# A fused conditional norm, gated feed-forward and ternary down product on one core: four weight blocks turned before unit 0, and the row sums, casts and magnitude sums of groups 0 and 1 placed anew

## The chip, the cores and the metric

One core of a Trainium2 chip runs the kernel. The metric is the device time of the program in microseconds. One further execution was profiled; every view shown below is of that one.

## The reference

x is 64 x 128 x 512, cond 64 x 128, norm_w 512 x 128, up_w 4096 x 512, down_w 512 x 2048, all float32.

```
scale = cond @ norm_w.T + 1.0
ms = mean(x * x, axis=-1, keepdims=True)
h = x * (scale[:, None, :] * rsqrt(ms + 1e-6))
val, gate = split(h @ up_w.T, 2, axis=-1)
h = val * gelu(gate)                          # exact gelu
hq = round(h * 127 / max|h| per row), back in units of h
wq = ternary(down_w * 1 / mean|down_w|), back in units of down_w
out = hq @ wq.T + x
```

## The kernel before

The 64 x 128 rows of x go in G = 16 groups of 4 batches (512 rows). In a group the up product is done in NU = 8 units of 256 value and 256 gate columns. A unit is one level of a Strassen-like scheme: seven products V1, V2, T2, T3, T1, T4, G2 instead of eight, each of weight block times a combination of x (A11, A12, S2, S3, S1, A22, S4). Each operand is split in a high and a low float16 half, and a product is 12 matmuls of 128 x 256 (high x high, high x low, low x high). `unit` on TensorE issues the seven; its waits are the bank's last reader, the operand halves (`ready_operand`, group 0 by lo0_ready) and the weight block (`ready_block` in group 0, wlo_ready; later ws_loaded for the five blocks that don't stay in SBUF). After eight units come the quantisation and `down` of the group before, 64 matmuls of 128 x 512.

Each of the five engines has an order written out by hand, and works through it strictly in order; semaphores join them. SyncE issues every DMA, transposes too, from one queue.

Group 0 also prepares the weights, in eight chunks c. For each: SyncE loads two halves of `stage` (load_stage), ScalarE sums rows' magnitudes (sum_rows), VectorE makes power-of-two scales (row_scales) and scales the value half, GpSimd scales the gate half (scale_gate) and makes blocks T3, T1, T2, T4 (make_t); TensorE turns each of seven blocks with four transposes through the identity (turn_weights, order W_ORDER = V1, V2, T3, T1, T2, T4, G2), through four PSUM banks in rotation; ScalarE casts the high half (weight_high), VectorE subtracts for the low half (weight_low), and SyncE stores the five blocks that don't stay to DRAM (store_weights). In unit u the turns of chunk u + 1 stand one behind each product. The rest of ScalarE's and VectorE's work per unit is the same in all groups: copies of products 1, 6, 7 out of PSUM (copy_p1, copy_u2, copy_p7), sums (value1, gate2, value2), gelu2 and gelu1, the gated products glu2 and glu1 into h, magnitude and a running maximum (max_step).

The next group's x is loaded in two halves (load_x), squared (square_pair), scaled by GpSimd's rms and VectorE's scale_tile, split in halves by ScalarE (high_rows, high_sums) and GpSimd (split_rows, split_sums), and turned by two DMA transposes from SyncE (turn_first, turn_sums).

The ternary down weights need the mean of |down_w|: four tiles of 1 MB go to `rawsum`, ScalarE sums each (sum_magnitudes, asum), TensorE adds over partitions (asum1), VectorE makes wrecip. In group 1 the four tiles are loaded a second time to `raw` (two slots), rounded (add_round), clipped (clip_down) and turned by four DMA transposes in units 4 to 7, each waiting for its tile; down(0) needs all four.

Of the kernel before, what the change touches and what calls it, by code (L numbers as in the profile page):

```python
# [40 lines left out]
def bass_bitlinear_glu_kernel(  # L41
# [30 lines left out]
    with ExitStack() as ctx:  # L72
# [65 lines left out]
        raw = stage_flat.rearrange("p (s f) -> p s f", s=2)  # L138
# [27 lines left out]
        raw_loaded = [sem("raw_loaded0"), sem("raw_loaded1")]  # L166
# [20 lines left out]
        lo0_ready = sem("lo0_ready")  # L187
        wsum1_ready = sem("wsum1_ready")
# [117 lines left out]
        def _(sp):  # L306
# [106 lines left out]


            for u in range(NU):
                load_weights(NU + u, u)
                if u == 0:
                    sp.wait_ge(wT_ready, 7 * NU)
                    for t in range(2):
                        sp.dma_start(raw[:, t, :], downw_t[t]).then_inc(raw_loaded[t], 16)  # L420
                if u == 1:
                    load_residual(0)
                if u == 3:
                    turn_first(2, 0, 0)
                if u >= 4:
                    t = u - 4
                    sp.wait_ge(vb_ready, t + 1)
# [3 lines left out]
                    dst = tern[:, :].rearrange("p (k d) -> p k d", k=NF)[:, :, t * P:(t + 1) * P]  # L431
# [907 lines left out]
```

## Time and profile before

| | |
|---|---|
| median of 3 runs | 1533.14 us (1532.29 to 1535.07) |
| profiled execution, its own time | 1530.69 us |
| its span, first to last instruction | 1528.9 us |
| TensorE matmul busy | 1463.4 us, 96% of the span |
| VectorE, ScalarE, GpSimd busy | 996.9, 707.7, 325.7 us |
| mean granted clock of TensorE | 0.984 |

The busy shares are means over stages of different kind; the rows in the section after the next say which stage each is of. A time in a timeline is counted from the start of the span. PE is TensorE's matmuls, PEld its weight loads, DVE VectorE, ACT ScalarE, POOL GpSimd, SPq SyncE's queue of DMA issues. A matmul group's duration reaches past the start of the next one, since matmuls are pipelined.

### The profile page before, as it was taken

The page shows a single profiled execution, that of the slowest core. Times are in us where ns is not written, and L with a number is a line of the kernel's source. Part 1 is how long each engine was busy: PE and PEld are TensorE (multiplying, and loading weights), DVE is VectorE, ACT ScalarE, POOL GpSimd, SP SyncE. Part 2 cuts the span into 40 slices and gives each one's busy share as a digit, 9 for nine tenths or more (in the row PEclk, how much of TensorE's full clock was granted, in tenths as well). Part 3 has the DMA queues.
Part 4 walks back from the last instruction along what each step waited for, and adds up shares of the span by engine and source line. Part 5 has one row for each costly group of instructions (what it writes and reads, how often), then busy time and mean ns, then how long its engine had stood idle before and what let it go on. Part 6 is the DMA issues. An engine that isn't in the chain of part 4 may idle for free.

```text
span 1528.9 us, 30630 instructions
## 1 busy us (share of the span) xinstructions
PE 1463.4 (96%) x12164; PEld 1204.6 (79%) x12164; DVE 996.9 (65%) x1352; ACT 707.7 (46%) x1149; POOL 325.7 (21%) x386
## 2 busy tenths in 40 slices
PE   5887798999999999999999999999999999999998
PEld 3876685887878788787878888787888878787883
DVE  5766476675667666675766666576676657576565
ACT  5766454453535345353435534343553535354342
POOL 3564012111222212112121201212120121222000
PEclk8999898999999999999999999999999999999999
DMA  5347976757556565666656475665647666555623
GB/s 172 129 161 225 282 220 139 218 181 203 183 155 181 172 202 177 193 185 184 175 161 216 148 198 181 186 175 165 209 149 210 192 177 187 156 192 158 198 104 83
DMA packets 175972, 274.57 MB, mean 180 GB/s; under 512 B 125296, under 2 KB 125872, under 8 KB 158448
## 3 DMA queue, kind: packets, MB, share of 16 engines
q1 hardware_dynamic: 175856, 272.83, 59.6%
q8 instruction: 96, 1.57, 0.4%
q14 instruction: 20, 0.16, 0.0%
HBM read 215.78 MB, written 27.39 MB: 159 GB/s over the span
## 4 chain that ended last, share of the span: by engine, by line
issue 59%; PE 23%; POOL 11%; DVE 3%; DMA 2%; ACT 2%; SPq 0%; POOLq 0%; DVEq 0%; ACTq 0%
PE banks L1121 17%; PE banks L1238 4%; POOL xs L524 3%; POOL ssum L516 1%; POOL ssum L518 1%; DMA hT<-xs 1%; POOL ssum L508 1%; POOL rstd L475 1%; POOL xs L514 1%; PE banks L1095 1%; ACT tern L601 1%; POOL ssum L509 1%; DMA wwin<-ws_scratch 1%; PE banks L1297 0%; DVE wwin L802 0%
## 5 line engine op out<-in xcount | busy, mean ns | idle before, releaser
L1121 PE MATMUL banks<-hT,wwin 128*128 128x256 f16 x7680 | 871.9, 274 | 32.4 <-ACT ta L616 19.0
L1121 PEld LDWEIGHTS banks<-hT,wwin 128*128 128x128 f16 x7680 | 753.0, 98 | 127.5 <-issue 22.1
L1121 PE MATMUL banks<-hT,wres 128*128 128x256 f16 x3072 | 362.4, 275 | 3.1 <-DMA hT<-xs 3.1
L1121 PEld LDWEIGHTS banks<-hT,wres 128*128 128x128 f16 x3072 | 302.9, 99 | 43.0 <-issue 3.3
L823 DVE TENSOR_TENSOR tcd<-banks,tcd 128x512 f32<-128x512 f32 x128 | 88.4, 691 | 216.6 <-PE banks L1121 216.6
L1238 PE MATMUL banks<-tern,q 128*128 128x512 bf16 x960 | 214.5, 379 | 0.0
L853 DVE TENSOR_TENSOR runmax<-tcd,runmax 128x1024 f32<-128x1024 f32 x112 | 139.6, 1246 | 106.1 <-ACT tcd L642 106.1
L1238 PEld LDWEIGHTS banks<-tern,q 128*128 128x128 bf16 x960 | 94.0, 98 | 103.3
L616 ACT COPY ta<-banks 128x512 f32<-128x512 f32 x128 | 75.0, 586 | 216.8 <-PE banks L1121 216.8
L651 ACT ACTIVATE tcd<-tcd,unscale 128x512 f32<-128x512 f32 x128 | 92.4, 722 | 140.3 <-DVE tcd L823 138.8
L862 DVE TENSOR_TENSOR h<-h,banks 128x1024 f32<-128x1024 f32 x128 | 154.8, 1211 | 0.0
L659 ACT ACTIVATE tcd<-banks,unscale 128x512 f32<-128x512 f32 x128 | 87.9, 687 | 139.1 <-PE banks L1121 138.8
L642 ACT ACTIVATE tcd<-h 128x1024 f32<-128x1024 f32 x112 | 118.7, 1060 | 25.9 <-DVE h L843 25.9
L622 ACT COPY tb<-banks 128x512 f32<-128x512 f32 x128 | 74.6, 583 | 109.8 <-PE banks L1121 109.8
L837 DVE SCALAR_TENSOR_TENSOR h<-tb,unscale,tcd 128x512 f32<-128x512 f32 x128 | 103.2, 807 | 27.4 <-ACT tcd L651 11.7
L647 ACT COPY tcd<-banks 128x512 f32<-128x512 f32 x128 | 75.0, 586 | 98.3 <-PE banks L1121 91.2
L469 POOL TENSOR_TENSOR msq<-ssq,rms_consts 128x2 f32<-128x2 f32 x32 | 7.4, 230 | 506.8 <-ACT ssum L564 506.8
L843 DVE SCALAR_TENSOR_TENSOR h<-ta,unscale,tcd 128x512 f32<-128x512 f32 x128 | 104.9, 820 | 4.7 <-ACT tcd L659 0.9
L818 DVE TENSOR_TENSOR ta<-banks,ta 128x512 f32<-128x512 f32 x128 | 87.7, 685 | 28.4 <-PE banks L1121 14.7
L524 POOL TENSOR_TENSOR xs<-ssum,xs 128x512 f16<-128x512 f32 x60 | 69.9, 1186 | 163.3 <-ACT xs L585 163.3
L895 DVE SCALAR_TENSOR_TENSOR xres<-banks,ctok,xres 128x512 f32<-128x512 f32 x64 | 47.7, 749 | 79.4 <-PE banks L1238 75.5
L828 DVE TENSOR_TENSOR tb<-banks,tb 128x512 f32<-128x512 f32 x128 | 87.6, 684 | 9.3 <-PE banks L1121 9.3
(108 smaller groups left out, 846.9 us busy)
## 6 DMA issues: line engine op xcount, KB each, us to landing
wwin<-ws_scratch SPq DMA_DIRECT2D x120, 1280.0 KB, 5.7
xres<-in_x_dram SPq DMA_DIRECT2D x68, 256.0 KB, 7.1
out_dram<-xres SPq DMA_DIRECT2D x128, 128.0 KB, 2.4
xin<-in_x_dram SPq DMA_DIRECT2D x60, 256.0 KB, 4.0
ws_scratch<-wwin SPq DMA_DIRECT2D x8, 1280.0 KB, 7.7
stage<-in_L_cond_up_w_dram SPq DMA_DIRECT2D x16, 512.0 KB, 4.5
sc<-scale_scratch SPq DMA_DIRECT2D x60, 128.0 KB, 3.8
q<-in_L_cond_down_w_dram SPq DMA_DIRECT2D x4, 1024.0 KB, 7.4
```

The source lines that it names most:

```text
L524: pool.tensor_tensor(xs[:, 2 * i:2 * i + 2, 1, :], ssum[:, 2 * i:2 * i + 2, :], xs[:, 2 * i:2 * i + 2, 0, :], ALU.subtract).then_inc(lo_re ...
L642: act.activation(dst, src, ACT.Abs).then_inc(abs_ready, 1)
L651: act.activation(tc, tc, ACT.Gelu, scale=unscale[:, u, 1:2]).then_inc(gelu2_ready, 1)
L659: act.activation(td, f_ps[u % 2], ACT.Gelu, scale=unscale[:, u, 1:2]).then_inc(gelu1_ready, 1)
L818: dve.tensor_tensor(t, v_ps, t, ALU.add).then_inc(val1_ready, 1)
L823: dve.tensor_tensor(tc, f_ps[u % 2], tc, ALU.add).then_inc(gate2_ready, 1)
L837: dve.scalar_tensor_tensor(out=h_half(u, 1), in0=two(tb[:, :]), scalar=unscale[:, u, 0:1], in1=two(tc), op0=ALU.mult, op1=ALU.mult).then_i ...
L843: dve.scalar_tensor_tensor(out=h_half(u, 0), in0=two(ta[:, u % 2, :]), scalar=unscale[:, u, 0:1], in1=two(td), op0=ALU.mult, op1=ALU.mult) ...
L853: dve.tensor_tensor(rm, tcd[:, :, :], rm, ALU.max).then_inc(maxstep, 1)
L862: dve.tensor_tensor(two(h_pair(u)), two(h_pair(u)), stat_ps.unsqueeze(1).to_broadcast([P, 2, NT]), ALU.mult).then_inc(hscaled, 1)
L1121: last = pe.matmul(ps[:, jj * TH:(jj + 1) * TH], wtile(u, w, w_part, jj, k), hT[:, par, a, a_part, k, :], start=fresh and first, stop=jj = ...
L1238: last = pe.matmul(down_ps[i % 2], q[:, k * NT + i * P:k * NT + (i + 1) * P], tern[:, k * D:(k + 1) * D], start=k == 0, stop=k == NF - 1)
```

## The change

- Start: the two first turns of x stand before the scale's small matmul; turn_weights(0, 0..3) waits for all of x, and blocks 4 to 6 of chunk 0 are turned behind the first and second product of unit 0. VectorE makes the four sums of x first; their high halves are cast in one go (his0_ready), and their low halves move from VectorE to GpSimd (los0_ready).
- The turns of chunks 1 and 2 are spread by a list over units 0 and 1: three of chunk 1 in unit 0; four of chunk 1 and all seven of chunk 2 in unit 1. ScalarE's and VectorE's orders for these units are written out one by one.
- Units 2 to 7: sum_rows in two halves at different places, output_scale behind gelu1, row_scales behind glu2; square_pair(1, 1) a unit earlier, high_rows and high_sums, split_rows and split_sums of group 1 a unit earlier, turn_first and turn_sums with them.
- Magnitude sums: one in unit 6 and three in unit 7 (two and two before); asum1 and its matmul go from after unit 7 and behind V1 to VectorE's first unit of group 1 and behind T3; weight_mean behind value2.
- Raw down tiles: three slots, the third in rawsum; loads at the start of group 1 and in unit 2; rounding and clipping in units 1, 2, 3, 5 (2 to 5 and 3 to 6 before); down transposes in units 2, 3, 4, 6 (4 to 7 before).

```diff
-        raw = stage_flat.rearrange("p (s f) -> p s f", s=2)
+        raw = [stage_flat[:, 0:FF], stage_flat[:, FF:2 * FF], rawsum[:, 1, :]]
...
 SyncE, group 0 and 1
             for c in range(NU):
+                if c in (2, 6):
+                    turn_first(1, c // 4, 1)
+                if c in (3, 7):
+                    turn_sums(1, c // 4, 1)
+                    load_x(1 + c // 7, 1 - c // 7)
                 if c + 3 < NU:
                     sp.wait_ge(wT_ready, 7 * (c + 2))
                     load_stage(c + 3)
-                if c in (4, 6):
-                    for t in range(2):
-                        if c == 6:
-                            sp.wait_ge(asum_ready, t + 1)
-                        sp.dma_start(rawsum[:, t, :], downw_t[c - 4 + t]).then_inc(rawsum_loaded[t], 16)
-                if c in (3, 7):
-                    turn_first(1, c // 4, 1)
-                if c == 4:
-                    turn_sums(1, 0, 1)
-                    load_x(1, 1)
+                if c in (4, 5):
+                    sp.dma_start(rawsum[:, c - 4, :], downw_t[c - 4]).then_inc(rawsum_loaded[c - 4], 16)
+                if c == 6:
+                    sp.wait_ge(asum_ready, 1)
+                    sp.dma_start(rawsum[:, 0, :], downw_t[2]).then_inc(rawsum_loaded[0], 16)
                 if c + 1 < NU:
                     store_weights(c + 1)
+            sp.wait_ge(asum_ready, 2)
+            sp.dma_start(rawsum[:, 1, :], downw_t[3]).then_inc(rawsum_loaded[1], 16)
...
             load_weights(NU - 1, NU - 1)
-            turn_sums(1, 1, 1)
-            load_x(2, 0)
...
+            sp.wait_ge(asum_ready, KD)
+            sp.wait_ge(wT_ready, 7 * NU)
+            load_raw(0)
             for u in range(NU):
                 load_weights(NU + u, u)
                 if u == 0:
-                    sp.wait_ge(wT_ready, 7 * NU)
-                    for t in range(2):
-                        sp.dma_start(raw[:, t, :], downw_t[t]).then_inc(raw_loaded[t], 16)
-                if u == 1:
+                    load_raw(1)
+                    load_raw(2)
+                if u in (2, 3, 4):
+                    turn_down(u - 2)
+                if u == 2:
+                    load_raw(3)
                     load_residual(0)
...
-                if u >= 4:
-                    t = u - 4
-                    sp.wait_ge(vb_ready, t + 1)
-                    if t < 2:
-                        sp.dma_start(raw[:, t, :], downw_t[t + 2]).then_inc(raw_loaded[t], 16)
-                    sp.wait_ge(vmin_ready, t + 1)
-                    ...
-                    sp.dma_start_transpose(dst, vb).then_inc(down_turned, 16)
...
+                if u == 6:
+                    turn_down(3)
...
 ScalarE, units 0 and 1, and the loop from unit 2 on
+            copy_p1(0, 0)
+            copy_u2(0, 0)
+            copy_p7(0, 0)
+            weight_high(1, 0)
+            gelu2(0, 0)
+            weight_high(1, 1)
+            gelu1(0, 0)
+            sum_rows(2, 0)
+            sum_rows(2, 1)
+            weight_high(1, 2)
             square_pair(1, 0)
+            copy_p1(1, 1)
+            weight_high(1, 3)
+            weight_high(1, 4)
...
-                if c + 2 < NU:
-                    sum_rows(c + 2)
+                if c == 7:
+                    sum_magnitudes(2)
                 if more:
                     weight_high(c + 1, 3)
+                if c + 2 < NU:
+                    sum_rows(c + 2, 0)
+                if more:
                     weight_high(c + 1, 4)
                 gelu2(c, c)
+                if c == 4:
+                    square_pair(1, 1)
+                if c + 2 < NU:
+                    sum_rows(c + 2, 1)
...
                 if c in (2, 6):
-                    high_rows(1, c // 4)
-                if c in (3, 7):
                     high_sums(1, c // 4)
...
+                if c == 6:
+                    sum_magnitudes(0)
+                if c == 7:
+                    sum_magnitudes(3)
...
 VectorE, unit 0 and 1
+            value1(0, 0)
+            gate2(0, 0)
+            weight_low(1, 0)
+            value2(0, 0)
+            weight_low(1, 1)
+            glu2(0, 0, False)
+            glu1(0, 0)
+            row_scales(2)
+            weight_low(1, 2)
+            scale_tile(1, 0, 0)
+            scale_tile(1, 0, 1)
+
+            weight_low(1, 3)
+            weight_low(1, 4)
...
 TensorE
+            def turns(u, k):
+
+                if u == 0:
+                    return (((0, 4),), ((0, 5), (0, 6)), (), ((1, 0),), ((1, 1),), (), ((1, 2),))[k]
+                if u == 1:
+                    return (((1, 3),), ((1, 4), (1, 5)), ((1, 6),), ((2, 0),), ((2, 1),), ((2, 2), (2, 3)),
+                            ((2, 4), (2, 5), (2, 6)))[k]
+                return ((u + 1, k),) if u + 1 < NU else ()
...
-            for i in range(7):
+            pe.wait_ge(hs_ready, TG)
+            for i in range(4):
                 turn_weights(0, i)
```

## Rows read from the trace of the kernel before

**Rows 1.** Busy time by stage; columns: stretch, its length, then each engine's busy time (instructions):
```profile
30.84:60.98 30.14, 26.29 (x225) 22.97 (x224) 21.19 (x41) 23.45 (x45) 16.35 (x14) 0.94 0.42 158
171.00:256.00 85.00, 74.32 (x648) 63.98 (x647) 57.68 (x76) 43.91 (x68) 11.82 (x17) 0.94 0.79 221
270.40:1507.00 1236.60, 1233.36 (x10418) 1020.91 (x10417) 814.99 (x1076) 546.30 (x880) 226.92 (x286) 1.00 0.59 179
```

**Rows 2.** TensorE's timeline in group 0; columns: start, duration, instruction, [idle before <-releaser]:
```profile
30.84 2.76 PE L1121 MATMUL banks<-hT,wres 128*128 128x256 f16 x12
...
36.23 1.47 PE L1121 MATMUL banks<-hT,wres 128*128 128x256 f16 x12
37.54 0.60 PE L1095 MATMUL banks<-ident,stage 128*128 128x128 f32 x4
37.98 1.47 PE L1121 MATMUL banks<-hT,wwin 128*128 128x256 f16 x12
...
47.73 1.47 PE L1121 MATMUL banks<-hT,wres 128*128 128x256 f16 x12
...
59.24 1.47 PE L1121 MATMUL banks<-hT,wwin 128*128 128x256 f16 x12 [0.86 <-DVE tcd L823]
...
60.98 1.47 PE L1121 MATMUL banks<-hT,wres 128*128 128x256 f16 x12
...
99.31 2.72 PE L1121 MATMUL banks<-hT,wwin 128*128 128x256 f16 x12 [4.89 <-ACT ta L616]
...
125.47 1.47 PE L1121 MATMUL banks<-hT,wres 128*128 128x256 f16 x12
```

**Rows 3.** TensorE's timeline from the end of group 0 to down(0):
```profile
146.33 8.38 PE L1121 MATMUL banks<-hT,wwin 128*128 128x256 f16 x60 [3.38 <-ACT ta L616]
157.76 2.72 PE L1121 MATMUL banks<-hT,wres 128*128 128x256 f16 x12 [3.05 <-DMA hT<-xs]
165.63 0.59 PE L1150 MATMUL banks<-asum,ones 128*128 128x1 f32 x2 [5.15 <-DVE asum L1007]
...
168.60 2.54 PE L1121 MATMUL banks<-hT,wwin 128*128 128x256 f16 x12
...
220.17 7.01 PE L1121 MATMUL banks<-hT,wwin 128*128 128x256 f16 x60 [2.83 <-ACT ta L616]
...
236.72 9.49 PE L1121 MATMUL banks<-hT,wwin 128*128 128x256 f16 x60 [6.92 <-ACT ta L616]
...
255.71 4.48 PE L1238 MATMUL banks<-tern,q 128*128 128x512 bf16 x20
```

**Rows 4.** ScalarE's timeline in unit 6 of group 1:
```profile
232.73 1.15 ACT L671 ACTIVATE stage<-stage,wrecip 128x1024 f32<-128x1024 f32 x1 [8.40 <-DMA stage<-in_L_cond_down_w_dram]
```

**Rows 5.** Timeline of SyncE's queue, two transposes (duration: time to issue):
```profile
146.59 7.13 SPq L335 DMA_TRANSPOSE hT<-xs  x1
...
222.15 10.20 SPq L432 DMA_TRANSPOSE tern<-tmpw  x1
```

**Rows 6.** VectorE by line, 16 to 157.76 us; columns: instruction xcount, busy us, mean ns, idle:
```profile
L802 DVE TENSOR_TENSOR wwin<-banks,wwin 128x512 f16<-128x512 f32 x40 | 27.2, 683 | 15.5 <-ACT wwin L610 15.5
...
L963 DVE TENSOR_TENSOR h<-h 128x512 f32<-128x512 f32 x1 | 1.7, 1675 | 0.0
...
L966 DVE TENSOR_TENSOR h<-h 128x512 f32<-128x512 f32 x1 | 0.7, 674 | 0.0
```

**Rows 7.** ScalarE by line, 16 to 157.76 us:
```profile
L610 ACT CAST wwin<-banks 128x512 f16<-128x512 f32 x40 | 22.3, 581 | 1.8 <-PE banks L1095 1.2 <-DMA ws_scratch<-wwin 0.5
L601 ACT ACTIVATE tern<-stage 128x1024 bf16<-128x1024 f32 x14 | 14.8, 1059 | 0.2
...
L664 ACT ACTIVATE q<-q 128x2048 f32<-128x2048 f32 x2 | 3.8, 1912 | 0.0
```

**Rows 8.** GpSimd by line, 16 to 157.76 us:
```profile
L482 POOL TENSOR_TENSOR stage<-stage,winv 128x1024 f32<-128x1024 f32 x8 | 15.2, 1895 | 48.3 <-DVE stage L797 48.3
```

**Rows 9.** DMA issues: count, KB each, median us to landing:
```profile
stage<-in_L_cond_up_w_dram SPq DMA_DIRECT2D x16, 512.0 KB, 4.5
```

More of the change, by code:

```diff
@@ L690, in _ @@
             weight_high(0, 1)
-            for i, k in enumerate((S3, S1, S2, S4)):
-                act.wait_ge(s0_ready, i + 1)
-                act.copy(hT[:, 0, k, 0, :, :], sf[:, i, :, :]).then_inc(hi0_ready, 1)
+            act.wait_ge(s0_ready, 4)
+            for k in (S2, S3, S1, S4):
+                act.copy(hT[:, 0, k, 0, :, :], sf[:, k - S3, :, :]).then_inc(his0_ready, 1)
             for i in range(2, 7):
                 weight_high(0, i)
-            sum_rows(1)
+            sum_rows(1, 0)
+            sum_rows(1, 1)
             output_scale(1)
-            square_pair(1, 0)
-            for c in range(NU):
+            copy_p1(0, 0)
[8 more added lines that the diff above has]
+            weight_high(1, 2)
+            square_pair(1, 0)
+            copy_p1(1, 1)
+            weight_high(1, 3)
+            weight_high(1, 4)
+            magnitude(0, 0)
+            weight_high(1, 5)
+            copy_u2(1, 1)
+            weight_high(1, 6)
+            output_scale(2)
+            copy_p7(0, 1)
+            weight_high(2, 0)
+            sum_rows(3, 0)
+            gelu2(1, 1)
+            weight_high(2, 1)
+            sum_rows(3, 1)
+            weight_high(2, 2)
+            weight_high(2, 3)
+            gelu1(0, 1)
+            for i in range(4, 7):
+                weight_high(2, i)
+            output_scale(3)
+            high_rows(1, 0)
+            for c in range(2, NU):
                 more = c + 1 < NU
                 copy_p1(c, c)
-                if c > 0:
-                    magnitude(0, c - 1)
+                if c == 7:
+                    sum_magnitudes(1)
+                magnitude(0, c - 1)
                 if more:
@@ L997, in _ @@
                 value2(c, c)
+                glu2(c, c, False)
+                if c + 2 < NU:
+                    row_scales(c + 2)
+                if c == 5:
+                    scale_tile(1, 1, 0)
+                    scale_tile(1, 1, 1)
                 if more:
                     weight_low(c + 1, 5)
-                glu2(c, c, False)
-                if more:
                     weight_low(c + 1, 6)
@@ L1005, in _ @@
             fold_max(0)
-            dve.wait_ge(asum_ready, KD)
-            dve.tensor_reduce(asum1[:, :], asum[:, :], AX_X, ALU.add).then_inc(asum1_ready, 1)
             def tile_of_unit(g, u):
@@ L1023, in _ @@
                 if u == 0:
-                    weight_mean()
+                    dve.wait_ge(asum_ready, KD)
+                    dve.tensor_reduce(asum1[:, :], asum[:, :], AX_X, ALU.add).then_inc(asum1_ready, 1)
                     token_scales(0)
@@ L1140, in unit, with turn_behind @@
                 ps = f_ps[u % 2]
-                if not isinstance(n, int) or n > 1:
+                def turn_behind(k):
+                    if preparing:
+                        for c, i in turns(u, k):
+                            turn_weights(c, i)
+                if n > 1:
                     pe.wait_ge(gelu1_ready, n - 1)
@@ L1147, in unit @@
                 product(ps, u, V1, A11, par, True).then_inc(p1_ready, 1)
-                if special and u == 0:
-                    pe.wait_ge(asum1_ready, 1)
-                    pe.matmul(down_ps[0][:, 0:1], ones[:, :], asum1[:, :], start=True, stop=True).then_inc(wsum_ready, 1)
-                if preparing and u < NU - 1:
-                    turn_weights(u + 1, 0)
-                if not isinstance(n, int) or n > 0:
+                turn_behind(0)
+                if n > 0:
                     pe.wait_ge(val1_ready, n)
@@ L1173, in unit @@
                     turn_max(0)
-                if preparing and u < NU - 1:
-                    turn_weights(u + 1, 2)
-                if not isinstance(n, int) or n > 0:
+                turn_behind(2)
+                if n > 0:
                     pe.wait_ge(val2_ready, n)
@@ L1183, in unit @@
                 product(g_ps, u, T3, S3, par, True).then_inc(p7_ready, 1)
-                if preparing and u < NU - 1:
-                    turn_weights(u + 1, 3)
+                if special and u == 0:
+                    pe.wait_ge(asum1_ready, 1)
+                    pe.matmul(down_ps[0][:, 0:1], ones[:, :], asum1[:, :], start=True, stop=True).then_inc(wsum_ready, 1)
+                turn_behind(3)
                 if u == 0:
@@ L1257, in _, with turn_x @@
             turn(stat_ps[0:1, 0:NBATCH], smax[0:NBATCH, :], ident[0:NBATCH, 0:NBATCH]).then_inc(smaxT_ready, 1)
-            pe.wait_ge(sone_ready, 3)
-            pe.matmul(stat_ps[:, 0:1], ones[0:1, :], sone[0:1, 1:2], start=True, stop=True).then_inc(spow_mm, 1)
-            for m in range(TG):
+            def turn_x(m):
                 pe.wait_ge(xn_ready, m + 1)
```

140 lines of the change are left out of this document (79 added, 61 removed).

## The prediction

> **What bounds the kernel now.** I read the busy time by stage first [rows 1]. From 270.4 us on, TensorE is busy in 1233.4 of 1236.6 us at full clock: groups 2 to 15 can give nothing, and the change doesn't touch them. Everything it can move lies before 270.4 us. There TensorE is busy in 26.3 of 30.1 us and in 74.3 of 85 us of the two stretches shown.
>
> Then TensorE's timeline. Two pieces repeat: a product of 12 matmuls comes every 37.54 - 36.23 = 1.31 us, and four turns of a weight block take 37.98 - 37.54 = 0.44 us [rows 2]. So a unit of seven products is 9.17 us, and a unit of group 0 that also turns the next unit's seven blocks is 9.17 + 7 x 0.44 = 12.2 us. The trace has 16.9 us for unit 0 (30.84 to 47.73), 13.25 us for unit 1 and, after 60.98, dearer ones: in each, 0.86 us of waiting for the gate's sum (59.24), in unit 4 4.89 us for a copy (99.31) [rows 2]. After a wait of over 3 us the next product takes about 2.7 us where 1.47 us is normal, at half clock, and the turn behind it doubles too: a restart costs some 1.6 us beside the wait. In the stretch between the groups there are waits of 3.38, 3.05 and 5.15 us, and late in group 1 of 2.83 and 6.92 us [rows 3]. The last two are put down to the copy of product 1, but ScalarE was itself held there, 8.40 us by a raw down tile that had not landed [rows 4], and the third product waits for its weight window as well. What holds both is SyncE's queue: issuing a transpose takes 7.13 us behind a store and a load in flight, 10.20 us behind a raw load, and the next window is only asked for afterwards [rows 5].
>
> **The change, part by part.** I carry the marks through in order. A1 to A7 below are my times for the changed kernel; durations that no row stands for (a gelu 0.7, a square 0.7, a copy or scales 0.5) are read from the same timelines.
>
> *Start.* V1's first product needs only four turned blocks and the low half of A11. The four sums of x now stand ahead of these on VectorE, at 19.1 us, while GpSimd still makes unit 0's T blocks (until 24.7 us). Such a sum took 1.675 us beside GpSimd and 0.674 us without it [rows 6]: a VectorE instruction with two SBUF operands waits until GpSimd's current one ends. Alternating with GpSimd's steps of some 1.3 us, the fourth sum ends at 26.0 us (21.9 us if nothing were held). One low half 0.6 and one weight low half 0.68 later V1 starts: A1 = 27.3 us, 3.5 us earlier than now [rows 2]. The Trainium skill, page "SBUF — State Buffer", section "SBUF: two separate sides", calls the shared port pair an exclusive lock, held for a whole instruction, for a VectorE operation with two SBUF inputs beside a GpSimd one. This case's rows agree (1.675 against 0.674 us). By the lock T2 of unit 0 comes at 37.2 us, without it 4 us earlier.
>
> *Unit 0.* V1 (restart, 2.6), three turns and V2 end at 32.8 us. T2 needs p1_copied, and ScalarE's copy now stands behind weight_high(0, 2..6), both halves of sum_rows(1) and output_scale(1). The last turned block reaches it at 32.9; casts to 33.5, two row sums of 1.06 + 0.19 less overlap = 1.2 us each to 35.9 [rows 7], scales 0.5, output_scale and copy 0.8: T2 at 37.2, now 37.98 [rows 2]. TensorE has been idle 4.4 us, so it restarts cold: 2.6 + about 0.3 extra in T3. Then T3, T1, T4, G2 at 1.31 and three turns of 0.44: V1 of unit 1 at A2 = 46.7 us (now 47.73). But only three of unit 1's seven blocks are turned by then; now all seven are.
>
> *Unit 1.* T2's block is turned only behind V2, and its low half stands on VectorE behind scale_tile(1, 0, ..), which waits for GpSimd's rms of the pair, which waits for square_pair on ScalarE. ScalarE: gelu1 to 47.1, two row sums to 49.4, a cast to 50.0, two squares to 51.4; GpSimd's three steps to 52.7; two scale_tiles of 0.75 (up to 1.9 more if scale_gate(2), 1.895 us [rows 8], goes first); two weight_lows of 0.68 [rows 6]: T2 at 55.4 to 57, taken as 56; TensorE stood ready at 50.6. That is 5.4 us, and a cold restart. Next is the load of stage 3: it is issued when block (1, 6) is turned, at 59.4, and 4.5 us is the median landing [rows 9], so sum_rows(3, 0) starts at 64.0, gelu2 and sum_rows(3, 1) end at 67.6 and weight_high(2, 2) at 68.1. VectorE's low of it is behind row_scales(3) and value2, at 70.0, and turning (2, 6) waits for that (its bank). V1 of unit 2: A3 = 70.5 us, where now it is 60.98 [rows 2]. Ends: 60.7 us if no wait appears, 72 us.
>
> *Units 2 to 5.* Here the halves of sum_rows stand apart, row_scales is behind glu2, output_scale behind gelu1: gate2's operand is then ready 0.5 us before G2, and the 0.86 us goes. I get 12.55 us for each of units 2 to 4 (0.3 for row_scales and the running maximum, which takes 1.6 us beside GpSimd). high_sums(1, 0) finds its transpose landed, because split_rows is one chunk earlier: the 4.89 us goes too. square_pair(1, 1) in chunk 4 delays row_scales(6) by 1.4 us: unit 5 is 13.8. V1 of unit 6: A4 = 70.5 + 3 x 12.5 + 13.8 = 121.9 us (now 125.47 [rows 2]). Ends 48.9 and 55 us for the four.
>
> *Unit 6 to T2 of group 1.* GpSimd has split_rows(1, 1) done at A4 + 12.6; the transpose is free of other transfers and lands at +16.5; high_sums to +17.6; sum_magnitudes(0), 1.9 + 0.2 [rows 7], to +19.7; only then copy_p1(7), so T2 of unit 7 waits 4 us (now 3.38 [rows 3]) and restarts cold; unit 7 ends at +28.3. SyncE: asum_ready 1 at +19.7, third down tile, store 7, then the transpose, held some 6 us for them (the row has 7.13 [rows 5]), x and scale rows 2.5, last tile at +29.6, landed at +35.5; sum_magnitudes(3), magnitude(0, 7), copy_p1 of 1.9 + 0.2, 1.0 and 0.5: +39.2. The weight window, issued at +30.3 behind 1.8 MB, lands at about +38. So T2 of group 1 comes at A5 = 161.1 us (now 168.60, which is 43.1 behind unit 6's start). The 5.15 us for asum isn't simply removed [rows 3]: the matmul moves behind T3, but ScalarE still has the sums ahead of the copy, and V2 merely runs before the wait. Ends: 33.5 (nothing held) and 43.1.
>
> *Rest of group 1.* T2 cold, the turns, T3, T1, T4, G2: 8.9 us, A6 = 170.0. Seven units 64.2 us. Down tiles 0 to 2 are asked for before unit 0 ends, so add_round never waits and the transposes of u = 2 to 4 lie behind a window or a residual, not right behind their own raw tile. They hold SyncE 3 to 7 us; windows are asked for at most 4.7 us late, against about 6 us of slack (11.8 us from ask to need, 5.8 us to land). Each add_round and clip_down lies beside products; in unit 2 VectorE's 10.0 us overruns 9.17. For that and the copy wait of unit 1 I add 1.2 us: down(0) at A7 = 235.4 us, now 255.71 [rows 3]. Ends: 73.1 us from A5 on, and 87.1 as now.
>
> Sum, after against now: start -3.5; unit 0 19.4 for 16.9, +2.5; unit 1 23.8 for 13.25, +10.5; units 2 to 5 51.4 for 64.5, -13.1; unit 6 to T2 of group 1 39.2 for 43.1, -3.9; from there to down(0) 74.3 for 87.1, -12.8. Together -20.3 us. The profiled span of 1528.9 becomes 1508.6, its execution 1530.69 becomes 1510.4; the median of the runs is 2.45 us above that execution, so **1512.8 us**, 1.3% less.
>
> **The rivals.** (a) The hand-placed first units mesh better than my chain: unit 1 costs 14 us instead of 23.8. For it: ScalarE and VectorE are busy only some 23 and 21 of 30 us there [rows 1]; against: T2 needs a block turned just before it. 1503 us. (b) Group 1's late waits stay, since the transposes still stand in a queue with more megabytes ahead (a fourth raw tile and 1 MB of residual at u = 2): 12.8 back, 1525 us. (c) Units 2 to 5 keep the gate's wait, and row_scales behind glu2 makes the next turn late by as much: 4 x 1.5, 1519 us. (d) Slower: the held transposes of u = 2, 3 and 4 each make a window as late as the 10.20 us one did. That one cost 6.92 us of waiting and 2.9 us of half clock, 9.8 us. Three of them make 29.5, so 1542 us; it decides from the third on (two cancel the gain). For it: SyncE's queue is in order and issues three transposes more in a row; against: each of the ones of now stood right behind a 1 MB raw load. (e) It does nothing on balance: (b) with unit 1 and the handover at their upper ends, 12.8 + 1.5 + 3.9, 1531 us.
>
> **How the numbers follow.** Forecast 0.46; (a) 0.17; (b) 0.14; (c) 0.10; (d) 0.08; (e) 0.05. The range 1501 to 1527 holds the forecast, (a), (b) and (c), less their tails, 0.82. 0.2% (3.1 us) is about what this measurement tells from no change: faster 0.87, same 0.05, slower 0.08.
>
> **What would show it.** V1 of unit 0 near 27 us; a wait of TensorE ahead of T2 of 4 us in unit 0 and of 5 us in unit 1, and unit 2 starting near 70, later than now; units of 12.5 us from there; no wait for tcd L823 of 0.86; a wait of some 8 us in the third product of group 1; no waits over 1 us in its units 1 to 7; groups 2 to 15 unchanged. It is wrong if unit 1 runs in under 16 us, if any wait of 3 us is left after 175 us, or if the steady groups differ by more than 2 us.

## The result, and the profile after

The changed kernel took 1529.48 us (median of 20 runs, 1525.8 to 1535.27), the kernel before, on the same chip, 1534.58 us (20 runs). The ratio is 0.9966, 95% interval 0.9954 to 0.9978: faster by 0.3%, where 1.3% was forecast. The profiled execution is 1527.22 us with a span of 1525.4 us, 3.5 us less than before.

TensorE's timeline after, in group 0 (columns as in [rows 2]):

```profile
27.02 2.71 PE L1201 MATMUL banks<-hT,wres 128*128 128x256 f16 x12 [3.94 <-DVE wres L859]
...
37.78 4.44 PE L1201 MATMUL banks<-hT,wwin 128*128 128x256 f16 x24 [4.32 <-ACT ta L630]
...
47.30 1.47 PE L1201 MATMUL banks<-hT,wres 128*128 128x256 f16 x12
...
57.58 2.74 PE L1201 MATMUL banks<-hT,wwin 128*128 128x256 f16 x12 [6.18 <-DVE wwin L859]
...
73.73 2.70 PE L1201 MATMUL banks<-hT,wres 128*128 128x256 f16 x12
...
113.11 1.47 PE L1201 MATMUL banks<-hT,wres 128*128 128x256 f16 x12
...
117.00 0.98 PE L1175 MATMUL banks<-ident,stage 128*128 128x128 f32 x4 [2.42 <-DVE stage L854]
...
129.65 1.47 PE L1201 MATMUL banks<-hT,wres 128*128 128x256 f16 x12
...
134.92 1.47 PE L1201 MATMUL banks<-hT,wwin 128*128 128x256 f16 x12 [1.61 <-ACT ta L630]
```

The first product starts 3.8 us earlier than in [rows 2], unit 1 starts 0.4 us earlier (47.30 against 47.73), and unit 2 starts 12.75 us later (73.73 against 60.98). Units 2 to 4 bring most of that back: the waits for the gate's sum and the 4.89 us of [rows 2] don't occur, and unit 5 starts at 113.11, 2.5 us later than before. Unit 5 loses again, at 117.00.

And from the end of group 0 to down(0), beside [rows 3]:

```profile
144.47 2.78 PE L1201 MATMUL banks<-hT,wres 128*128 128x256 f16 x24
151.07 8.38 PE L1201 MATMUL banks<-hT,wwin 128*128 128x256 f16 x60 [3.81 <-ACT ta L630]
159.28 2.78 PE L1201 MATMUL banks<-hT,wres 128*128 128x256 f16 x24
172.51 2.72 PE L1201 MATMUL banks<-hT,wwin 128*128 128x256 f16 x12 [10.44 <-ACT ta L630]
...
187.48 4.10 PE L1201 MATMUL banks<-hT,wwin 128*128 128x256 f16 x36 [0.70 <-ACT tb L636]
...
207.29 4.11 PE L1201 MATMUL banks<-hT,wwin 128*128 128x256 f16 x36 [0.80 <-ACT tb L636]
...
217.87 4.25 PE L1201 MATMUL banks<-hT,wwin 128*128 128x256 f16 x36 [1.24 <-ACT tb L636]
...
237.59 4.10 PE L1201 MATMUL banks<-hT,wwin 128*128 128x256 f16 x36 [1.02 <-ACT tb L636]
...
250.91 6.85 PE L1328 MATMUL banks<-tern,q 128*128 128x512 bf16 x31
```

The three waits of [rows 3] at the handover (3.38, 3.05, 5.15 us) have become two, 3.81 and 10.44 us, and the third product of group 1 starts 3.9 us later than before. The late waits of 2.83 and 6.92 us are gone; five of 0.3 to 1.2 us stand in that stretch (the fifth is 0.32 us), where the kernel before had two small ones, of 0.61 and 0.32 us, beside them. Busy time by stage tells the same, the last two stretches being those of [rows 1]: TensorE is idle 5.6 of 85 us where it was 10.7, and the groups behind keep their times. From the start of down(0) to the end of the span it is 1274.5 us for 1273.2 before, so of the 4.8 us gained at down(0) 3.5 are left in the span.

```profile
27.02:73.73 46.71, 33.33 (x236) 27.74 (x237) 24.81 (x42) 26.38 (x50) 21.64 (x18) 0.88 0.28 102
171.00:256.00 85.00, 79.37 (x682) 66.98 (x684) 64.42 (x87) 48.32 (x73) 15.51 (x21) 0.98 0.79 236
270.40:1507.00 1236.60, 1230.27 (x10358) 1017.54 (x10384) 816.10 (x1077) 546.94 (x880) 226.75 (x286) 1.00 0.59 178
```

What made the third product late stands in two other timelines. SyncE's queue (the transpose is a row like those of [rows 5]):

```profile
150.49 0.35 SPq L393 DMA_DIRECT2D q<-in_L_cond_down_w_dram  x1
150.88 0.42 SPq L356 DMA_DIRECT2D ws_scratch<-wwin  x1
151.35 8.50 SPq L343 DMA_TRANSPOSE hT<-xs  x1
159.89 1.32 SPq L315 DMA_DIRECT2D xin<-in_x_dram  x2
161.25 2.15 SPq L321 DMA_DIRECT2D sc<-scale_scratch  x2
163.44 0.58 SPq L397 DMA_DIRECT2D q<-in_L_cond_down_w_dram  x1
164.15 0.35 SPq L352 DMA_DIRECT2D wwin<-ws_scratch  x1
```

and ScalarE's:

```profile
168.94 1.91 ACT L678 ACTIVATE q<-q 128x2048 f32<-128x2048 f32 x1 [8.77 <-DMA q<-in_L_cond_down_w_dram]
170.76 0.19 ACT L678 ACTIVATION_READ_ACCUMULATOR q<-q 128x1 f32 x1
170.85 1.04 ACT L656 ACTIVATE tcd<-h 128x1024 f32<-128x1024 f32 x1
171.80 0.56 ACT L630 COPY ta<-banks 128x512 f32<-128x512 f32 x1
```

The transpose holds SyncE for 8.50 us, so the last tile is asked for only at 163.44 and lands 5.5 us later, and the weight window is asked for only at 164.15 and lands at 172.05, 7.9 us later. ScalarE stands in front of the tile for 8.77 us with the copy that TensorE needs queued behind it.

### The profile page after: what moved, and what is told of

The parts are those of the page before. It is cut to its first block, busy times and chain, and to the rows that moved or that the text cites. A ratio compares the mean times of both kernels' runs of the same rounds, so it can differ in the third digit from the quotient of the medians.

```text
span 1525.4 us, 30598 instructions
## 1 busy us (share of the span) xinstructions
PE 1461.1 (96%) x12133; PEld 1205.1 (79%) x12164; DVE 1003.3 (66%) x1348; ACT 706.0 (46%) x1149; POOL 332.1 (22%) x390
## 4 chain that ended last, share of the span: by engine, by line
issue 70%; POOL 15%; PE 10%; DMA 2%; DVE 1%; ACT 1%; SPq 1%; POOLq 0%; DVEq 0%; ACTq 0%
PE banks L1201 7%; POOL xs L534 3%; PE banks L1328 2%; POOL ssum L526 2%; POOL ssum L528 2%; POOL ssum L518 1%; POOL rstd L485 1%; POOL xs L524 1%; POOL ssum L519 1%; POOL tmpw L509 1%; DMA wwin<-ws_scratch 1%; POOL stage L492 1%; POOL xs L521 1%; POOL tmpw L499 1%; PE banks L1392 0%
## 5 line engine op out<-in xcount | busy, mean ns | idle before, releaser
L1328 PE MATMUL banks<-tern,q 128*128 128x512 bf16 x930 | 210.5, 379 | 1.6
```

Source lines behind the costliest of these rows:

```text
L1328: last = pe.matmul(down_ps[i % 2], q[:, k * NT + i * P:k * NT + (i + 1) * P], tern[:, k * D:(k + 1) * D], start=k == 0, stop=k == NF - 1)
```

## The experiments

Times given as a mark (a start) are starts on TensorE counted from the span's start; "T2 of group 1" is its third product, "down(0)" the down product of group 0. A mark comes from one profiled execution. Between executions of the same code so far, marks of the changed kernel and its relatives agree to about 1 us up to unit 5, and at unit 6 one stood 2.8 us off; the kernel before and the run with only its down tiles changed stand 2 us apart at units 1 and 2. Where the time of a single execution is given, it says little by itself: the 20 runs of the changed kernel go from 1525.8 to 1535.27 us.

**Undo the start.** The changed kernel with the turns, sums and orders of units 0 and 1 of before:

```diff
-            for i in range(4):
+            for i in range(7):
...
-                if u == 0:
-                    return (((0, 4),), ((0, 5), (0, 6)), (), ((1, 0),), ((1, 1),), (), ((1, 2),))[k]
```

> The changed kernel with the start and units 0 and 1 in the order of the kernel before (seven blocks turned ahead of unit 0, seven turns per unit, low halves of the sums of x on VectorE, units 0 and 1 in the common loop). Theory A, the first units are the price: unit 2 of group 0 starts near 60 us instead of 73.7, everything behind moves by the same 12.5 us, down(0) at about 238 us, median about 1517 us. Rival B, what the first units lose is covered later, since the handover between the groups waits for down tiles and the weight window whatever came first: unit 2 starts near 60 us too, but down(0) stays within 3 us of 251 and the median within 3 us of 1529.

1521.98 us, ratio to the kernel before 0.9919 (0.9893 to 0.9945): faster than the changed kernel (0.9966). Unit 2 starts at 64.44 instead of 73.73, T2 of group 1 at 164.97 instead of 172.51 and down(0) at 243.65 instead of 250.91. So the new start and the new orders of units 0 and 1 cost 7.3 us together, though with them the first product comes 4.6 us earlier (27.02 against 31.58). The first theory held in kind and not in size: unit 2 was expected near 60, and of the 9.3 us gained there 7.3 reach down(0), where 12.5 were expected. What the handover takes of an earlier start is small: the gain is 9.0 us at V1 of group 1 and 7.5 us at T2.

**The four down tiles, undone and alone.** First the changed kernel with two slots and the old places of rounding, clipping and transposes, then the kernel before with nothing but the new ones:

```diff
-        raw = [stage_flat[:, 0:FF], stage_flat[:, FF:2 * FF], rawsum[:, 1, :]]
+        raw = [stage_flat[:, 0:FF], stage_flat[:, FF:2 * FF]]
...
-                if u in (2, 3, 4):
-                    turn_down(u - 2)
```

> The changed kernel with the raw down tiles as before: two slots, rounding in units 2 to 5 of group 1, transposes in units 4 to 7. Theory A, the three slots and the earlier places took away the late waits of group 1: 2.8 and 6.9 us of waiting and a restart come back, the 3.8 us of waits for copy_u2 go, down(0) some 8 us later than in the changed kernel (259 us), median about 1537 us. Rival B, the waits went because of other parts (the magnitude sums and the x loads placed anew): down(0) stays near 251 us, median near 1529 us.

> The kernel before with only the raw down tiles changed: three slots, loads, rounding, clipping and transposes at the new places. Theory A: the part is worth the same alone, down(0) near 247 us instead of 255.7, median about 1526 us, faster than the whole change. Rival B: it needs the other parts; median near 1534 us.

Undone: 1537.57 us, ratio 1.0022 (1.0002 to 1.0042), barely slower than the kernel before, with down(0) at 260.32 (259 expected). Alone: 1527.45 us, ratio 0.9955 (0.9928 to 0.9982), with down(0) at 248.27 (247 expected), which is the whole change's result with one part of it. From T2 of group 1 to down(0) it is 86.96 us undone and 77.75 us alone, against 87.11 before and 78.40 in the changed kernel. The undone one has the old waits again, at the units of [rows 3]:

```profile
225.68 7.01 PE L1200 MATMUL banks<-hT,wwin 128*128 128x256 f16 x60 [1.80 <-ACT ta L629]
...
241.36 9.47 PE L1200 MATMUL banks<-hT,wwin 128*128 128x256 f16 x60 [6.05 <-ACT ta L629]
```

The slots with their new places are worth some 9 us at the marks and 7 to 9 us of time, and everything else in the change comes to nothing or a little less.

**The two scalings of unit 1 later.** 

```diff
-            scale_tile(1, 0, 0)
-            scale_tile(1, 0, 1)
-
             weight_low(1, 3)
             weight_low(1, 4)
+            scale_tile(1, 0, 0)
+            scale_tile(1, 0, 1)
```

> The changed kernel with scale_tile(1, 0, ..) of group 1 behind weight_low(1, 4) on VectorE instead of ahead of weight_low(1, 3). Theory A, the 6.18 us wait of T2 in unit 1 is made of that wait for the row factors of x and the held port: T2 starts near 53.3 us instead of 57.6 (ScalarE's casts end at 53.2), the wait is under 2.5 us, unit 2 starts 4 us earlier (69.7 instead of 73.7). Rival B, the load of stage 3 or the last turned block sets unit 2's start: T2 is earlier, but unit 2 starts within 1 us of 73.7.

One execution, 1522.51 us: T2 of unit 1 starts at 53.30 and waits 2.82 us instead of 6.18 (under 2.5 was expected), and unit 2 starts at 68.70, 5.0 us earlier, of which 0.9 stood there already at unit 1. At T2 of group 1 it is 4.7 us ahead, at down(0) (248.14) 2.8 us: the restart behind T2 is longer (the next product takes 2.61 us, for 1.47), and in unit 6 a weight window is waited for, 2.00 us, where the changed kernel's execution waited 1.02 us for a copy. The span is 1520.7 us, 4.7 us less; 1.9 of these lie behind down(0), where the code is the same.

**What holds T2 of group 1.** Three runs: ScalarE's copy (copy_p1) ahead of the last sum of a down tile; the weight window ahead of the last down tile; both:

```diff
+                    copy_p1(NU, 0)
...
-            sp.wait_ge(asum_ready, 2)
-            sp.dma_start(rawsum[:, 1, :], downw_t[3]).then_inc(rawsum_loaded[1], 16)
...
+            sp.wait_ge(asum_ready, 2)
+            sp.dma_start(rawsum[:, 1, :], downw_t[3]).then_inc(rawsum_loaded[1], 16)
+            load_x(2, 0)
```

> The changed kernel with ScalarE's copy_p1 of group 1's unit 0 ahead of sum_magnitudes(3). Theory A, the third product there waits for two things that end within 0.4 us of each other, the copy (172.4) and the weight window (issued 164.15, landed 172.05): the wait of 10.4 us stays over 9.5 us. Rival B, the copy behind the down tile's sum is the only cause: the wait falls to under 4 us.

> The changed kernel with SyncE asking for the weight window as soon as the last store has landed, then the last down tile for the magnitude sum, then x of group 2. ScalarE's order is unchanged. Theory A (two causes): the window lands near 166 us, but the copy still stands behind the tile's sum; the tile is issued no more than 3 us earlier, so T2 is 0 to 3 us earlier. Rival B, the window is the only cause: T2 5 us or more earlier.

> Both of the last two edits. Theory A: only together they free T2: it starts near 166.5 us instead of 172.5; the sum of the down magnitudes may then hold TensorE behind T3 by up to 2 us; down(0) 4 to 6 us earlier than 250.9. Rival B (one cause): the same as the better one of the two alone.

Alone neither does anything: the wait is 11.52 us (copy first, 1529.71 us) and 11.60 us (window first, 1531.08 us). In other runs that left this place alone it was 11.22 to 11.94 us, so the changed kernel's 10.44 is the short end. With the copy first, ScalarE has it done at 161.46 and TensorE still waits for the window. With the window first T2 was expected 0 to 3 us earlier and came 2.0 us later (174.50): the window then lands 6.2 us after it is asked for, but the tile behind it takes 9.1 us where it took 5.5, and the copy stands behind the tile. Together T2 starts at 165.94, but a third piece of work takes the wait over, and the time stays, 1530.33 us, with down(0) at 251.96 (4 to 6 us before 250.9 was expected):

```profile
165.94 2.72 PE L1205 MATMUL banks<-hT,wwin 128*128 128x256 f16 x12 [4.43 <-issue]
174.45 1.12 PE L1179 MATMUL banks<-ident,runmax 128*128 128x128 f32 x4 [5.80 <-DVE runmax L918]
```

The turn of the row maxima waits for the last unit's magnitude, which ScalarE computes behind the last tile's sum.

**All three moved.** That magnitude ahead of the last sum as well (it is ScalarE's work, not VectorE's as the expectation has it):

```diff
+                    copy_p1(NU, 0)
+                    magnitude(0, NU - 1)
```

> The changed kernel with the three operations that were found one behind the other at the end of group 0 moved together: the group's weight window is asked for ahead of the down tiles, ScalarE copies part 1 of the last values ahead of the last tile's sum, and VectorE takes the last product's magnitudes ahead of its last sum of raw rows. Theory A (the wait of 10.44 us is a queue of three late things, and the time goes to whichever is left): TensorE starts turning group 1's first weight rows at about 166 instead of 172.5, the wait of 5.80 us that the run with two of them had shown ahead of the turn of the magnitudes is gone, and the down product of group 0 starts 4 to 6 us before 250.91, at 245 to 247. Rival (the work of this stage is bound by the bytes asked for, so each order is as good): the down product starts within 1.5 us of 250.9.

1531.51 us, down(0) at 254.04: the first theory missed. Of the 3.1 us that this is behind the changed kernel, 2.5 stood there already at V1 of group 1, before anything that was moved (the turn at unit 5 waited 4.23 us in this execution, 2.42 in the other). From V1 of group 1 to down(0) it is 92.3 us against 91.6: no gain, as the rival had it, though down(0) itself is not within its 1.5 us. T2 does come 5.8 us sooner after V1 of group 1 (7.40 us after it, against 13.23), and the maxima's wait is gone. But the last tile now lands late for the rest: TensorE waits 1.44 us for the sum (asum), and then a down transpose holds SyncE for 8.94 us and VectorE's clip of the next tile waits for it, with 4.75 us on TensorE.

```profile
202.66 8.94 SPq L425 DMA_TRANSPOSE tern<-tmpw  x1
```

```profile
215.59 1.23 DVE L972 TENSOR_SCALAR tmpw<-q 128x2048 bf16<-128x2048 f32 x1 [5.03 <-DMA tern<-tmpw]
```

```profile
175.09 0.38 PE L1281 MATMUL banks<-asum,ones 128*128 128x1 f32 x2 [1.44 <-DVE asum L1106]
...
219.82 5.64 PE L1205 MATMUL banks<-hT,wwin 128*128 128x256 f16 x36 [4.75 <-ACT tb L638]
```

With this order of loads the handover's gain is given back within group 1, and of the 10.44 us none is had by moving the waits about. That leaves asking for the loads themselves sooner, which is tried below.

**VectorE's clips one unit later,** so that they don't hold the copy that T1 waits for (copy_u2, which stands behind the magnitude of the unit before, and so behind VectorE's glu1):

```diff
-                if u in (1, 2, 3, 5):
-                    clip_down(min(u - 1, 3))
+                if u in (2, 3, 6):
+                    clip_down(min(u - 2, 3))
```

> The changed kernel with clip_down in group 1 behind value1 of the next unit (tile 2: behind glu1) instead of ahead of glu1. Theory A, the four waits of T1 for copy_u2 there (0.70, 0.80, 1.24, 1.02 us) and the gaps beside them come from glu1, and behind it magnitude and copy_u2, standing behind the 1.9 us of clipping: those of units 3 and 4 go, the ones of units 1 and 6 stay (they have the squares of x), down(0) 2 to 3 us earlier. Rival B, the copies are held by ScalarE's rounding: nothing changes, or SyncE's later transposes make weight windows late and it is slower.

One execution, 1535.21 us, down(0) at 255.36, where 2 to 3 us before 250.9 was expected; from T2 of group 1 it is 81.61 us for 78.40. Both theories have a part. The waits for copy_u2 in units 3 and 4 are gone, as the first had it, and that of unit 6 too; the one of unit 1 stays at 0.69 us, and the kernel before has it as well (0.61). So those three, 3.06 us in sum, came from the clips. But the transposes on SyncE, and with them the windows, come later, as the second had it; TensorE waits for windows in group 1, and 2.12 us for another copy:

```profile
216.15 4.11 PE L1203 MATMUL banks<-hT,wwin 128*128 128x256 f16 x36 [1.08 <-DMA wwin<-ws_scratch]
222.37 2.79 PE L1203 MATMUL banks<-hT,wwin 128*128 128x256 f16 x24 [2.12 <-ACT tcd L661]
239.63 6.72 PE L1203 MATMUL banks<-hT,wwin 128*128 128x256 f16 x60 [2.68 <-DMA wwin<-ws_scratch]
```

**Raw rows of chunk 6 before the second half of group 1's x.** The expectations call chunk 6 "product 6"; its blocks are turned in unit 5.

```diff
                 if c in (3, 7):
                     turn_sums(1, c // 4, 1)
-                    load_x(1 + c // 7, 1 - c // 7)
+                    if c == 7:
+                        load_x(2, 0)
...
                     load_stage(c + 3)
+                if c == 3:
+                    load_x(1, 1)
```

With it goes a second edit: ScalarE's square_pair(1, 1) moves behind output_scale.

> The changed kernel with SyncE asking for the raw rows of product 6 ahead of group 1's x, and ScalarE squaring group 1's first block behind the output scale of unit 6 instead of ahead of it. If the waits in unit 6 (2.42, 1.61 and 0.60 us) come from raw rows that landed behind the x load, the turn of product 6 waits 1 us or less and unit 7 starts 2 to 3.5 us before 144.47. Rival: VectorE is the bound of this stretch (its sums and casts fill it), and then unit 7 starts within 1 us of 144.5 whatever is loaded first.

One execution, 1527.43 us. The wait of 2.42 us is gone (in the last kernel below, which has this order too, it is as well) and unit 6 starts at 127.45, 2.2 us earlier. ScalarE's timeline in the changed kernel, and then here, says what the wait was made of:

```profile
110.94 1.06 ACT L615 ACTIVATE tern<-stage 128x1024 bf16<-128x1024 f32 x1 [1.04 <-DMA stage<-in_L_cond_up_w_dram]
...
113.09 0.62 ACT L578 ACTIVATE ssum<-xin 128x512 f32<-128x512 f32 x1
...
114.52 1.04 ACT L615 ACTIVATE tern<-stage 128x1024 bf16<-128x1024 f32 x1
```

```profile
110.70 1.07 ACT L618 ACTIVATE tern<-stage 128x1024 bf16<-128x1024 f32 x1
...
112.84 1.06 ACT L618 ACTIVATE tern<-stage 128x1024 bf16<-128x1024 f32 x1
```

The raw rows came 1.04 us late, and the squares of x between the two row sums added some 1.5 us (2.52 us from the end of the first sum to the start of the second, 1.07 us here). The run moved both, so it doesn't part them further than these rows do. Unit 7 is 1.35 us earlier, between the two theories, and T2 of group 1 1.3 us, after a wait of 11.29 us; down(0) is where it was, at 250.65. The turn and the product behind T2 took 1.06 and 2.19 us here for 0.70 and 1.47, so the small gain went into a longer restart.

**A new handover.** The first three sums spread over units 5 to 7, the last after ScalarE's copies of unit 7's products, the third and fourth tile asked for ahead of the transposes:

```diff
+                if c == 6:
+                    for t in range(2):
+                        sp.wait_ge(asum_ready, t + 1)
+                        sp.dma_start(rawsum[:, t, :], downw_t[t + 2]).then_inc(rawsum_loaded[t], 16)
+                    turn_first(1, 1, 1)
...
+            turn_sums(1, 1, 1)
...
+            load_x(2, 0)
```

> The changed kernel with its end of group 0 ordered anew: the sums of the raw down rows are spread so that the first stands in product 5, the second behind the copy of product 6's weights, the third and fourth behind ScalarE's copies of the last values, loads of down rows 2 and 3 stand ahead of the transposes that SyncE issues for group 1, and the weight window and group 2's x stand behind them. Theory A (the handover loses 8 to 9 us to an order of issue, not to work): the wait of 3.81 us at 151.07 is gone, TensorE turns group 1's first rows at about 163 instead of 172.5, the down product of group 0 starts about 9 us before 250.91 and the run ends 8 to 9 us earlier, near 1521, a ratio of 0.991 to 0.993 to the kernel before. Rival (bound by work there): the waits move to other places of the same stretch and the time stays within 3 us of the changed kernel's.

1520.65 us, ratio 0.9917 (0.9892 to 0.9941). The wait of 3.81 us is gone, T2 starts at 164.01, 8.5 us earlier (163 was expected), and down(0) at 244.36, 6.6 us earlier (9 expected). The transpose is issued in 3.00 us where it took 8.50: its tile was asked for some 13 us before, and the store some 6.5 us:

```profile
153.85 3.00 SPq L343 DMA_TRANSPOSE hT<-xs  x1
156.98 0.50 SPq L352 DMA_DIRECT2D wwin<-ws_scratch  x1
```

```profile
164.01 2.72 PE L1205 MATMUL banks<-hT,wwin 128*128 128x256 f16 x12 [6.03 <-DMA wwin<-ws_scratch]
...
228.63 6.72 PE L1205 MATMUL banks<-hT,wwin 128*128 128x256 f16 x60 [2.07 <-DMA wwin<-ws_scratch]
```

What is left is the window: 156.98 to 164.0, 7 us from ask to landing.

**All of it.** Old start, chunk 6's rows first and new handover, by the edits of those three runs, with the three slots kept:

> All that the runs so far point to, together: unit 0 to 5 placed as in the kernel before (8 us for it), the new handover (8 to 9 us), product 6's raw rows ahead of group 1's x and the squares behind the output scale (0 to 3 us), with the changed kernel's three slots for down rows kept. Theory A (the three are independent parts of one chain): 1529.5 less 17 to 20, 1509 to 1513 us. Rival (the gains overlap, since the handover waits for the same loads): 1516 to 1521, no better than the best run of one part.

1507.09 us (median of 6, 1504.91 to 1508.69), ratio 0.9822 (0.9795 to 0.9849): the best of all, 26.2 us under the kernel before in the same series (1533.28), where the changed one was 5.1 us under it in its own. That is below the 1509 to 1513 us of the theory that adds the parts. Its marks:

```profile
117.82 1.47 PE L1149 MATMUL banks<-hT,wres 128*128 128x256 f16 x12
...
150.66 2.72 PE L1149 MATMUL banks<-hT,wwin 128*128 128x256 f16 x12 [4.67 <-DMA wwin<-ws_scratch]
...
229.28 7.07 PE L1269 MATMUL banks<-tern,q 128*128 128x512 bf16 x32
```

At down(0) it is 21.6 us ahead of the changed kernel. The start alone gave 7.3 and the handover alone 6.6; the rest, 7.8 us, is in neither. Some of it can be placed: against the run of the handover alone it is 9.05 us ahead at unit 5, 11.2 at unit 6 (113.45 and 128.98 there, 104.40 and 117.82 here), with chunk 6's rows and the squares placed anew, 13.35 at T2 of group 1 and 15.1 at down(0), with shorter waits for windows (4.67 and 1.31 us for 6.03 and 2.07). In the old handover the old start's gain shrank from 9.0 us (V1 of group 1) to 7.5 (T2); in the new one it grows from 12.0 to 13.35. About 1 us of it is scatter between executions: up to unit 5 the code is that of the run with the old start, which stands at 105.38 there. The medians tell the same: 21.1 us more gained over the kernel before than the changed kernel has, where the old start alone has 7.0 and the new handover alone 7.5. Rows first and the old start were not tried apart in the new handover, so how much each brings there stays open.

## Why the prediction missed, and where it held

The sign and most mechanisms were right; the size was not. The marks, term by term (us, forecast and measured): first product 27.3 and 27.02; unit 0 19.4 and 20.28; unit 1 23.8 and 26.43; units 2 to 5 51.4 and 55.92; unit 6 to T2 of group 1 39.2 and 42.86; from there to down(0) 74.3 and 78.40. Together 235.4 and 250.91: 15.5 us, every term but the first too small, in one direction; 1.3 us more lie behind down(0), which was taken as unchanged. The steps that failed are four terms of the sum. Units 2 to 5 had nothing for a load that stands behind x, for restarts or for a longer running maximum (4.5 us). In the rest of group 1 the clips were taken to lie beside products (4.1 us). At the handover the transpose was priced at 6 us of issue and took 8.50 (3.7 us for the term). In unit 1 the pair of scalings and the load of stage 3 were priced too low (2.6 us). Two of the terms came out beyond the bounds that were stated for them: unit 2's start at 73.73 (at most 72) and units 2 to 5 at 55.92 (at most 55).

**The start** held: 27.3 forecast, 27.02 measured. VectorE's four sums of x took 1.44, 1.76, 1.64 and 1.63 us beside GpSimd, as [rows 6] had it at 1.675, and T2 came at 37.78 for 37.2. The Trainium skill, page "SBUF — State Buffer", section "SBUF: two separate sides", describes an exclusive lock there, by which the four sums and with them T2 were to come 4 us later than without it; these times agree with the lock.

**Unit 0** held within 0.9 us, all of it ahead of T2: wait 4.32 us for 4.4 forecast, and the cold restart as priced.

**Unit 1** was 2.6 us too small; rival (a), a cheap unit 1, fell. The wait for T2 was forecast at 5.4 us and is 6.18 us: the pair of scalings took 3.03 us beside GpSimd's scale_gate, where I counted 1.5 and kept the rest as a bound.

```profile
53.29 3.03 DVE L868 SCALAR_TENSOR_TENSOR xin<-xin,rstd,sc 128x512 f32<-128x512 f32 x2 [1.43 <-POOL rstd L485]
```

The run with the scalings later has the wait at 2.82 us. Then stage 3: asked for at 61.20 (59.4 forecast, 1.6 of it inherited from T2), its sum began at 66.93, 5.7 us after the ask, where the median of 4.5 us [rows 9] was taken. The median in the kernel after is itself longer:

```profile
stage<-in_L_cond_up_w_dram SPq DMA_DIRECT2D x16, 512.0 KB, 5.3
```

**Units 2 to 5** is the largest miss, 4.5 us. The gate's wait went (it was read as 0.86 us in each unit; in units 2 and 5 of the kernel before it is 2.12 us), the 4.89 us went, unit 3 was 12.5 us as forecast: rival (c) fell. But unit 2 started cold (V1 2.70 us) and took 13.46 us; unit 4 took 13.42, 0.45 of it a wait for a copy behind a running maximum of 2.16 us (1.6 forecast); and unit 5 took 16.54 us for 13.8. There I charged square_pair with 1.4 us of ScalarE, which it took, and nothing else. The raw rows of chunk 6, asked for behind x, came another 1.04 us late, and the wait of 2.42 us that the two made brought a restart (the turn 0.98 and the product 2.77 us for 0.60 and 1.47). With both moved unit 5 took 13.42 us, 3.1 less. I had counted only ScalarE's instructions for the moved load_x, not the queue that it stands in, and no restart.

**Unit 6 to T2 of group 1**, 3.7 us: T2 of unit 7 waited 3.81 us as forecast (4). The transpose held SyncE 8.50 us (6 forecast), x and scale rows 3.5 us (2.5 forecast), so the last tile was asked for 33.8 us after unit 6's start for 29.6, and landed at 39.3 for 35.5; the window landed at 42.4 for 38. The landing times themselves were near what I gave them (5.5 us for 5.9, and 7.9 for 7.7). The mechanism was the forecast one; what was too small is the time on SyncE ahead of the two. It was also worse than one wait: tile sum, window and magnitude are all late, each hiding the next, as the three orders of it showed.

**The rest of group 1**, 4.1 us. The late waits went, so rival (b) fell, and the run with two slots brought them back: the 12.8 us that I gave this part is 8.7 in the marks (87.11 before, 78.40 after). What failed is "each add_round and clip_down lies beside products". ScalarE's copy_u2 stands behind the magnitude, the magnitude behind VectorE's glu1, and the clip of 1.9 us stands ahead of that on VectorE. The clip of unit 3 even had to wait for the transpose of the tile before it, which held SyncE for 7.33 us:

```profile
213.63 1.23 DVE L968 TENSOR_SCALAR tmpw<-q 128x2048 bf16<-128x2048 f32 x1 [1.52 <-DMA tern<-tmpw]
```

Five waits of 4.08 us in sum, for 1.2 forecast, and the units are 1.3 us longer beside; the run with the clips later takes three of the five away, so that cause is shown. Moving the clips was no way out, though. Rival (d), windows late by the transposes, fell for this kernel, but is what happened with the clips one unit later; and in three of the other runs with the changed kernel's places for the down tiles (the later scalings, the copy first and the new handover) a window in unit 6 was waited for too, 2.00, 2.00 and 2.07 us. So the slack that the forecast counted on was used up there.

**Rival (e)**, no net effect, had a time (1531 us) near the result, and by half of its mechanism: the upper ends of unit 1 and of the handover came, the late waits of (b) did not. That it came near is in part luck: the 4.5 us of units 2 to 5, which it left alone, stood in for what (b) didn't bring.

What the sum did not see is that these are six terms of one chain, with a load behind nearly each one. The load of stage 3 was taken at its median and came 1.2 us later than that; that of chunk 6 was taken as never waited for; the last down tile and the weight window took about the time given, but were asked for 4 us later, behind other issues of the same queue.

## What to carry to other kernels

Where an engine's queue is written out by hand, follow what a moved DMA is asked for behind, and the DMAs behind it: here x ahead of raw rows, with its squares between two row sums, cost 3.1 us, and a tile and a store ahead of a transpose cost 5.5 us of issue time plus all that was queued. If a wait names one releaser, look for what else is late by then; two fixes to one wait of 10.44 us gave no time, singly or together, while asking for the loads sooner, with the sums spread over three units, gave 8.5 us at the same mark. Starting the first product earlier is worth only what the second unit leaves of it: 4.6 us early was 7.3 us late at down(0).

## What the runs showed of the hardware

A DMA transpose held SyncE's queue the longer, the fresher the transfers asked for ahead of it: 8.50 and 8.67 us right behind a tile of 1 MB and a store, 3.00 and 2.02 us where the tile had been asked for some 13 us earlier and the store some 6.5 (the two were not tried apart), 1.80 and 1.46 us in quiet places. In the changed kernel its data stood ready 1 us before it began, so the 8.50 us are no wait for them. All that is asked for after it waits with it. Which of two loads is asked for first moved both landings: the last down tile landed 5.5 us after it was asked for ahead of the weight window and 9.1 us behind it, the window 7.9 us behind the tile and 6.2 us ahead of it (x of group 2 stood ahead of both in the first order and behind both in the second). A pair of VectorE scalings took 3.03 us beside a GpSimd instruction of 1.89 us, and 1.40 us in group 1 with none beside it; here it stood in a place where that costs time. And a product of 12 matmuls right behind the waits of 3.94, 6.18 and 10.44 us of the changed kernel took 2.71, 2.74 and 2.72 us for 1.47, and so did those behind 4.43, 6.03 and 4.67 us in the experiments (2.72 each); behind 2.82 us it took 2.10 us.
